# Turning the own rows of the first norm by transposing transfers instead of TensorE

### Which function is being tuned?

```python
def _layernorm(x, axis=-1, eps=1e-5):
    m = jnp.mean(x, axis=axis, keepdims=True)
    v = jnp.var(x, axis=axis, keepdims=True)
    return (x - m) / jnp.sqrt(v + eps)

# attention on the normed x: 16 heads of 128, chunks of 128 rows
q = (x @ Wq).reshape(B, T, H, D); k = (x @ Wk)...; v = (x @ Wv)...
q = _rotary(q); k = _rotary(k)
def step(kv, qkv):
    inter = jnp.einsum('bhcd,bhde->bhce', qi * q_decay[None, :, :, None], kv)
    scores = jnp.einsum('bhcd,bhsd->bhcs', qi, ki) * dmask[None]
    intra = jnp.einsum('bhcs,bhse->bhce', scores, vi)
    kv_new = r_C[None, :, None, None] * kv + jnp.einsum('bhcd,bhce->bhde', ki * k_decay[None, :, :, None], vi)
    return (kv_new, inter + intra)
attention = _rms_norm(attn, rms_w) @ Wo

# feed-forward on the normed x: fwht is a Walsh-Hadamard transform over 8192
hidden = fwht(jax.nn.silu(x @ W1.T) * (x @ W3.T))
out = hidden @ W2.T

x = x + attention(_layernorm(x))
x = x + feed_forward(_layernorm(x))
```

### What does the change do?

The own rows 9 to 15 are no longer turned by TensorE and ScalarE. SyncE issues four transposing transfers for each, one for a quarter (128x512) of the row, from `xn` straight to `xln`; two stand between the turns of K and Q of the chunk before, two behind them. Row 8, and rows 0 to 7, stay with TensorE. GpSimd's weight loads of the own steps and ScalarE's loads of x for them are issued after the turned Q of the chunk before has landed (`qk_placed`). For chunk 4 ahead the load of x is issued one weight piece sooner, VectorE's measuring and norm stand before the decays of V, and its turning on TensorE stands before V of step 3 instead of behind it.

```diff
@@ -380,7 +380,7 @@
             if n == 3:
                 e.wait_ge(s("wk_landed2"), 16)
             if n == 4:
-                e.wait_ge(s("wv_landed1"), 16)
+                e.wait_ge(s("wv_landed0"), 16)
             src = xa_h if n < 8 else x_h
             e.dma_start(out=xland[row_buffer(n)][:, :], in_=src.ap()[n % 8 * 128:(n % 8 + 1) * 128, :]
                         ).then_inc(s(f"x_landed{row_buffer(n)}"), 16)
@@ -394,7 +394,7 @@
             e.dma_start(out=qds[:, :], in_=qd_h.ap()[g]).then_inc(s("masks_landed"), 16)
             e.dma_start(out=rmss[:, :], in_=rmsr_h.ap()[g]).then_inc(s("masks_landed"), 16)
 
-        def turn_qk(i):
+        def turn_k(i):
             g, m = i // 8, i % 8
             if i:
                 e.wait_ge(s("scored"), i)
@@ -403,6 +403,9 @@
             e.wait_ge(s("proj_act"), SCALAR_READ[own(g, m, 0)])
             e.dma_start_transpose(out=qkT[:, 512:1024].rearrange("p (h t) -> p h t", h=4), in_=ktok[m % 2][:, :]
                                   ).then_inc(s("qk_placed"), 16)
+
+        def turn_q(i):
+            g, m = i // 8, i % 8
             e.wait_ge(s("rotated"), turn_own(g, m, 1) + 1)
             e.wait_ge(s("proj_act"), SCALAR_READ[own(g, m, 2)])
             e.dma_start_transpose(out=qkT[:, 0:512].rearrange("p (h t) -> p h t", h=4), in_=qtok[:, :]
@@ -413,6 +416,14 @@
             at = i * 512
             e.dma_start_transpose(out=OT[:, at:at + 512].rearrange("p (h t) -> p h t", h=4), in_=otok[:, :]
                                   ).then_inc(s("o_placed"), 16)
+
+        def turn_row(n, parts):
+
+            e.wait_ge(s("ln1_normed"), n + 1)
+            for q in parts:
+                e.dma_start_transpose(
+                    out=xln[:, :].rearrange("p (k t) -> p k t", t=T)[:, 4 * q:4 * q + 4, (n - 8) * 128:(n - 7) * 128],
+                    in_=xn[n % 2][:, quarter(q)]).then_inc(s(f"row_turned{n % 2}"), 16)
 
         for n in range(10):
             load_x(n)
@@ -420,16 +431,24 @@
                 load_tables(0)
         for g in range(4):
             if g:
-                turn_qk(8 * g - 1)
+                turn_k(8 * g - 1)
+                turn_q(8 * g - 1)
                 turn_o(8 * g - 2)
                 turn_o(8 * g - 1)
                 load_tables(g)
             for m in range(8):
                 if m >= 1:
-                    turn_qk(8 * g + m - 1)
+                    turn_k(8 * g + m - 1)
+                if g == 0 and m < 7:
+                    turn_row(9 + m, (0, 1))
+                if m >= 1:
+                    turn_q(8 * g + m - 1)
                 if m >= 2:
                     turn_o(8 * g + m - 2)
-        turn_qk(31)
+                if g == 0 and m < 7:
+                    turn_row(9 + m, (2, 3))
+        turn_k(31)
+        turn_q(31)
         turn_o(30)
         turn_o(31)
         for gi in range(128):
@@ -524,7 +543,8 @@
             for m in range(8):
                 if m >= 2:
                     carry(g, 8 + m - 2)
-                load_next(g, 8 + m)
+                if m == 0:
+                    load_next(g, 8)
                 e.wait_ge(s("state_mm"), 15 * g + 8 + m - 1)
                 if m >= 2:
                     e.wait_ge(s("qk_placed"), 32 * (8 * g + m - 1))
@@ -533,6 +553,8 @@
                     carry(g, 7)
                 if 8 * g + m:
                     e.wait_ge(s("qk_placed"), 32 * (8 * g + m))
+                if m:
+                    load_next(g, 8 + m)
                 rotate(turn_own(g, m, 1), own(g, m, 2), qtok)
         carry(3, 14)
         for mi in range(64):
@@ -656,25 +678,23 @@
                     attend(8 * g - 1)
                 if p:
                     add_to_state(g, p - 1)
-                if g == 0 and p > 3:
+                if g == 0:
                     turn_normed("ln1", p + 1, xn[(p + 1) % 2])
                 project(ahead(g, p, 1), lambda k: xlna[:, of_chunk(k, p)], WV[g], "wv_landed" if p == 0 else None, 16 * (g + 1))
-                if g == 0 and p == 3:
-                    turn_normed("ln1", 4, xn[0])
                 if g and p == 0:
                     score(8 * g - 1)
             for m in range(8):
                 i = 8 * g + m
-                if g == 0:
-                    e.wait_ge(s("ln1_placed"), 2 * (8 + m + 1))
+                if g == 0 and m == 0:
+                    e.wait_ge(s("ln1_placed"), 18)
+                elif g == 0:
+                    e.wait_ge(s(f"row_turned{m % 2}"), 64 * ((m + 1) // 2))
                 project(own(g, m, 0), lambda k: xln[:, of_chunk(k, m)], WK[g])
                 if m == 0:
                     add_to_state(g, 7)
                 project(own(g, m, 1), lambda k: xln[:, of_chunk(k, m)], WV[g])
                 if m >= 1:
                     score(i - 1)
-                if g == 0 and m < 7:
-                    turn_normed("ln1", 9 + m, xn[(9 + m) % 2])
                 project(own(g, m, 2), lambda k: xln[:, of_chunk(k, m)], WQ[g], "wq_landed" if m == 0 else None, 16 * (g + 1))
                 if m >= 1:
                     attend(i - 1)
@@ -848,9 +868,9 @@
         pass_part(ahead(0, 1, 0), ktok[1])
         root("ln1", 3)
         place_normed("ln1", 3, xlna, 3)
+        root("ln1", 4)
         e.wait_ge(s("state_mm"), 1)
         pass_part(ahead(0, 2, 0), ktok[0])
-        root("ln1", 4)
         for g in range(4):
             for p in range(0 if g else 3, 8):
                 if p >= 2:
@@ -868,19 +888,19 @@
                     root("ln1", p + 2)
             for m in range(8):
                 i = 8 * g + m
-                if g == 0 and m < 5:
-                    load_x(11 + m)
                 e.wait_ge(s("state_mm"), 15 * g + 8 + m - 1)
                 if m >= 2:
                     e.wait_ge(s("qk_placed"), 32 * (i - 1))
                 pass_part(own(g, m, 0), ktok[m % 2])
+                if g == 0 and 1 <= m < 5:
+                    e.wait_ge(s("qk_placed"), 32 * m)
+                if g == 0 and m < 5:
+                    load_x(11 + m)
                 if g == 3 and m == 7:
                     load_x_again(0)
                 copy_v(own(g, m, 1), i)
                 if g == 0 and m < 6:
                     root("ln1", 10 + m)
-                if g == 0 and m < 7:
-                    place_normed("ln1", 9 + m, xln, 1 + m)
                 if i:
                     e.wait_ge(s("qk_placed"), 32 * i)
                 pass_part(own(g, m, 2), qtok)
@@ -936,8 +956,10 @@
 
         def norm(tag, n, dst, src):
             e.wait_ge(s(f"{tag}_rstd"), n + 1)
-            if n >= 2:
+            if n >= 2 and (tag == "ln2" or n < 11):
                 e.wait_ge(s(f"{tag}_turned"), 2 * n - 2)
+            elif n >= 11:
+                e.wait_ge(s(f"row_turned{n % 2}"), 64 * ((n - 9) // 2))
             e.tensor_scalar(dst[:, :], src[:, :], mv[n % 2][:, 0:1], rstd[n % 2][:, :], ALU.subtract, ALU.mult
                             ).then_inc(s(f"{tag}_normed"), 1)
 
@@ -1029,13 +1051,13 @@
         measure_x(3)
         norm_x(3)
         rotary_products(turn_ahead(0, 2), ahead(0, 2, 0), cosp, sinp, 2)
+        measure_x(4)
+        norm_x(4)
         decay_v_ahead(0, 0)
         decay_v_ahead(0, 1)
         update_state(0, 0)
         decay_v_ahead(0, 2)
         update_state(0, 1)
-        measure_x(4)
-        norm_x(4)
         for g in range(4):
             for p in range(0 if g else 3, 8):
                 if g == 0:
```

### What did one profiled run look like?

One profiled execution on the slowest core, in us unless ns is written; L12 is line 12 of the kernel. 1 busy time (PEld: TensorE's weight loads), 2 busy tenths in 40 slices (PEclk: granted clock), 3 DMA queues, 4 the chain that ended last, 5 costly groups with the idle time before them and its releaser, 6 DMA issues.

```text
span 2135.2 us, 28033 instructions; the slowest of 8 cores (2123.3 to 2135.2 us)
## 1 busy us (share of the span) xinstructions
PE 2086.3 (98%) x10352; PEld 973.9 (46%) x10352; DVE 814.5 (38%) x1305; ACT 243.2 (11%) x370; POOL 269.5 (13%) x476
## 2 busy tenths in 40 slices
PE   5889999999999999999999999999999999999999
PEld 2445444444444444444444444444444434444444
DVE  4655334243355421221412134413322593343432
ACT  2222010010011121111111111111111000000000
POOL 1223323333330000000000000000000000000000
PEclk9999999999999999999999999999999999999999
DMA  9763712615544644444444444444444654566662
GB/s 215 186 131 65 136 30 57 111 34 94 94 83 124 196 129 76 73 74 75 75 73 74 75 74 74 73 76 74 75 73 76 187 179 154 181 172 212 174 211 79
DMA packets 114275, 236.26 MB, mean 111 GB/s; under 512 B 59104, under 2 KB 59232, under 8 KB 110048
## 3 DMA queue, kind: packets, MB, share of 16 engines
q0 software_dynamic: 27648, 100.68, 28.6%
q1 hardware_dynamic: 73824, 93.35, 15.2%
q10 hardware_dynamic: 12672, 40.46, 5.8%
HBM read 305.74 MB, written 16.78 MB: 151 GB/s over the span
## 4 chain that ended last, share of the span: by engine, by line
PE 93%; DMA 4%; DVE 2%; issue 1%; POOL 0%; ACT 0%; DVEq 0%; ACTq 0%; SPq 0%; POOLq 0%
PE pP L557 28%; PE pl L741 20%; PE pg L732 20%; PE p L748 19%; DMA slotB<-wv_t 2%; DMA qkT<-qtok 1%; PE pX L577 1%; PE pg L720 1%; PE pg L719 1%; PE pA L613 1%; DMA w2land<-w_t 0%; PE pS L586 0%; DVE xln L1133 0%; DVE mom L931 0%; PE pg L696 0%
## 5 line engine op out<-in xcount | busy, mean ns | idle before, releaser
L741 PE MATMUL pl<-xln,wb 128*128 128x512 bf16 x2016 | 445.4, 379 | 0.0
L732 PE MATMUL pg<-xln,wb 128*128 128x512 bf16 x2016 | 445.4, 379 | 0.0
L748 PE MATMUL p<-wb,hid 128*128 128x512 bf16 x1856 | 402.5, 379 | 4.2 <-DVE xln L1133 4.2
L1144 DVE TENSOR_TENSOR htmp<-gsil,pl 128x1024 bf16<-128x1024 bf16 x64 | 78.2, 1222 | 652.2 <-PE pl L741 640.2
L741 PEld LDWEIGHTS pl<-xln,wb 128*128 128x128 bf16 x2016 | 197.3, 98 | 237.9
L732 PEld LDWEIGHTS pg<-xln,wb 128*128 128x128 bf16 x2016 | 197.3, 98 | 237.8
L748 PEld LDWEIGHTS p<-wb,hid 128*128 128x128 bf16 x1856 | 181.0, 98 | 225.3 <-issue 8.4
L1132 DVE TENSOR_TENSOR wb<-w2land 128x512 bf16<-128x512 f32 x128 | 88.4, 691 | 182.4 <-PE p L748 166.4
L908 ACT ACTIVATE gsil<-pg 128x1024 bf16<-128x1024 f32 x64 | 65.6, 1025 | 771.0 <-PE pg L732 771.0
L1112 DVE TENSOR_TENSOR hid<-hid 128x1024 bf16<-128x1024 bf16 x160 | 110.3, 690 | 9.7
L1113 DVE TENSOR_TENSOR hid<-hid 128x1024 bf16<-128x1024 bf16 x160 | 109.7, 685 | 0.0
(11 more groups left out here) (104 smaller groups left out, 1672.0 us busy)
## 6 DMA issues: line engine op xcount, KB each, us to landing
wb<-w_t POOLq DMA_DIRECT2D x128, 512.0 KB, 5.1
w2land<-w_t SPq DMA_DIRECT2D x128, 512.0 KB, 4.4
xland<-xa SPq DMA_DIRECT2D x8, 1024.0 KB, 13.3
xs<-x ACTq DMA_DIRECT2D x8, 1024.0 KB, 6.3
xp_s<-xs ACTq DMA_DIRECT2D x8, 1024.0 KB, 4.4
xland<-x ACTq DMA_DIRECT2D x6, 1024.0 KB, 6.4
xlna<-wo_t POOLq DMA_DIRECT2D x8, 512.0 KB, 5.5
xln<-xp_s ACTq DMA_DIRECT2D x16, 256.0 KB, 13.0
```

Source lines behind the costliest of these rows:

```text
L732: mm = e.matmul(pg[par][:, HALF[half]], wb1[par][:, k * 128:(k + 1) * 128], xln[:, col(k, half)], start=(k == 0), stop=(k == 15))
L741: mm = e.matmul(pl[par][:, HALF[half]], wb3[par][:, k * 128:(k + 1) * 128], xln[:, col(k, half)], start=(k == 0), stop=(k == 15))
L748: return e.matmul(p8[tc][:, :], hid[:, hs:hs + 128], w2_tile(mblk, d, p), start=(at == 0), stop=(at == 63))
L1144: e.tensor_mul(htmp[par][:, :], gsil[par][:, :], pl[par][:, :]).then_inc(s("gated"), 1)
```

### How long did it take before?

| | before |
|---|---|
| time, median of 3 (lowest to highest) | 2133.44 us (2132.74 to 2135.16) |
| time of the profiled execution | 2136.75 us |
| its span, slowest core | 2135.2 us |
| TensorE busy | 2086.3 us, 98% |
| VectorE busy | 814.5 us, 38% |
| ScalarE busy | 243.2 us, 11% |
| GpSimd busy | 269.5 us, 13% |
| chain that ended last | TensorE 93%, DMA 4%, VectorE 2%, issue 1% |

### What happened to the run time?

About level: a run takes 0.39% more time than it did.

The changed kernel is slower. It took 2141.29 to 2143.91 us beside 2132.74 to 2137.55 us of the kernel before; the ratio is 1.0039, with a 95% interval of 1.0023 to 1.0056. Executions in which one or both halves of the chip ran at a lower clock are left out of every time and ratio here.

A forecast was written before the change was run, and what follows sets the result against it. TensorE was taken to bound group 0 nearly everywhere and the feed-forward behind. The terms -7.8 - 5 - 2.5 - 1 + 2.5 gave -13.8 us, so 2120 us, 8 times in 10 between 2112 and 2132.

The forecast's parts named there:

- The seven turns of own rows taken off TensorE: Group 0, first 200 us: seven own-row turns, five short and two long, leave TensorE's chain, saving 7.8 us.
- TensorE's wait for the turned Q: Two scores in group 0: holding weights and x back until Q lands returns 5 of 8.1 us.
- Chunk 4 ahead, measured, normed and turned sooner: TensorE's 4.8 us wait for the copy into xlna, behind VectorE's measuring: measuring sooner returns some 2.5 us.
- The rows that land late under loads: Own steps of group 0: if the 28 added transfers overlap, only late first rows cost time, 2.5 us.
- The clock: TensorE in group 0: two stalls fewer spare a microsecond or so of lowered clock.
- transfers served one at a time: Own steps: seven transfers need 17.5 us against 12.1, six steps lose 5.4 us each, about 2152 us; any slowdown: 0.11.

### Why was the prediction wrong?

The main cause of the outcome: the transposing transfers of a row run on the same DMA engines as the loads of x and weights of that step, hardly move while such a load runs, and land too late for the projection that needs them. In the changed kernel TensorE waits 13.2 to 17.9 us a core for them. With the own rows turned by TensorE again, and all else of the change kept, the kernel is 0.49% faster than before. With all 28 row transfers kept and the loads beside them made light (rows 10 to 15 of x loaded in a sixteenth of their columns, so that part of the input is left out, and the weight pieces issued together in the last own step), these waits are 0 to 0.4 us; with the pieces spread over the last four steps instead, the kernel is 0.47% faster than before.

Point by point:

- The seven turns of own rows taken off TensorE, forecast 7.8 us: right in size. Where no stall stands in front, a turn takes 0.89 us on the chain, 6.2 us for seven; the rest was the price of the stalls in front of two of them. With light loads the own steps of group 0 took 89.5 us with the row transfers, against 95.8 with the turns on TensorE and full loads: 6.3 us.
- TensorE's wait for the turned Q, forecast to fall by 5 of 8.1 us: right, and more. With loads held back until Q has landed, no core waits over 0.9 us for a turned Q in the first 215 us. With the turns on TensorE the own steps of group 0 take 95.8 us in the mean of the cores and 96.7 on the slowest, from 103.6 and 107.8 before, and most of the 0.49% should come from there. That run also has the part on chunk 4, and none has the holding back alone.
- Chunk 4 ahead, measured, normed and turned sooner, forecast 2.5 us: the mechanism did not come out. TensorE's 4.8 us wait for its copy went, but the wait for the last pieces of V's weights rose by 3 to 4 us, since x was loaded ahead of them, and the first own step starts at 99.7 us as before. The part alone gave a ratio of 0.9988 (0.9977 to 0.9999), 2.6 us with an interval from 0.2 to 4.9; that it contains the forecast is luck, since the gain is not where it was expected.
- The rows that land late under loads, put down as 2.5 us and for the first rows only, "if they overlap": this is the step that failed. The prediction had read that a turned Q took 9.41 us beside the loads against 2.5 us in the median, and took that away from Q; it hardly charged it to the rows, which now stand in Q's place. TensorE waited 15.0 us for rows in the mean of the cores, in two to four steps of the seven, not only in the first.
- The clock, forecast as 1 us gained: the sign was wrong. On the slowest core each new stall is followed by a K projection at a granted clock of 0.50 to 0.60 in the window of 6 us around its start, which cost 7.0 us there, and 5.2 us in the mean of the cores.

The sum as it should have been, for a core in the mean, against the turns on TensorE: 15.0 us of waits and 5.2 us of lowered clock, less 6.2 us of turns, is 14.0 us; the own steps took 110.1 instead of 95.8 us, 14.3 more.

The rival that the prediction named, transfers served one at a time, is not what happened: beside light loads seven transfers a step pass in steps of 11.25 us with a median landing of 2.5 us. Nor is it enough to say that a step has too little DMA time in all. By the packet times, seven transfers (0.68 us of the sixteen engines each in light steps, 27 of them in 40.6% of 45 us) and both loads (3.6 us for 1 MB of x and 3.0 us for a weight piece, from 3.74 and 1.77 MB in 26.9% and 21.4% of 48 us in the changed kernel) make an estimated 11.4 us of a step of 11.3, so nothing is to spare. But such times are no fixed price: with light loads, one weight piece, on one core, held a quarter for 12.83 us, and its packets took 75.3% of the engines meanwhile, 9.6 us. What the rows show is who was served. Beside the quarter that took 12.64 us in the changed kernel, the load of x took 89.6% of the engines from 136.8 to 140.2 us and no packet of a transposing transfer began; the weights took 76.7% up to 144 us and the transfers 22.0%; then the transfers came through together. Why a load, once it runs, keeps the transfers back so far is open. No run took only some of the transfers away beside the same loads, and none made the loads light with the turns on TensorE. Loads put back at their old place gave 1.0014 (0.9985 to 1.0043), with shorter waits for rows and the waits for Q back: the place alone doesn't cure it.

The Trainium skill's page "DMA: Bandwidth & Descriptors", in its section on queues, rings and completion order, says that each DMA engine goes round the queues it has work for, packet by packet. The trace agrees only in part: a quarter on SyncE's queue goes from 2.5 to 12.64 us when loads of ScalarE's and GpSimd's queues are under way, without waiting for one of them by a semaphore, and from 140.2 to 144 us packets of both queues begin; but for the 3.4 us before, 111 packets of the load began and none of SyncE's queue. Whether that queue had a packet ready then, no row shows.

### What carries over to other kernels?

Work taken off the busiest engine and given to DMA is free only where its transfers land in time beside the loads of that very stretch. Adding up what transfers and loads need per step is a first check, but here, on one core, one weight piece was enough to hold a transfer for longer than a step; the time to take is that of such a transfer beside such a load. A transfer that was seen to be slow beside a load says what any other transfer will suffer in that place, so whoever clears the road for one must ask what is put into its place. And a change of several parts is worth timing by parts: here the loads held back, together with chunk 4, were good for half a per cent, and the row transfers more than ate it.

### What did the runs show of the hardware?

- A transposing transfer of 128x512 bf16 lands in 2.4 to 2.5 us alone, took 12.64 us beside one load of x and one weight piece, 12.83 us beside one weight piece of 512 KB and 64 KB of x, and 25.62 us beside four weight pieces of 512 KB and the first of the next: the same instruction, ten times apart. While a load of x took 89.6% of the DMA engines, for 3.4 us, no packet of such a transfer began.
- The price of a stall is more than its length: 5.31 us of idling were followed by 16 matmuls in 6.51 instead of 3.62 us, at a granted clock of 0.50; after 2.66 us of idling on another core they took 3.61 us.
- The time of all cores is that of the worst: the wait for Q before was 2.9 us on one core and 8.2 us on another with the same program. With loads held back and turns on TensorE the eight cores' own steps differ by 1.1 us (95.6 to 96.7) instead of 8.8 us (99.0 to 107.8), and the kernel's gain, 0.49% or 10.4 us (interval 6.8 to 14.1), lies nearer to the 11.1 us of the slowest core than to the 7.8 us of the mean, though the interval holds both.
